# Edge sums of a graph network: register words of four rounds by one load

## The chip, the cores and the metric

The kernel runs on one core of one Trainium2 chip. The metric is the device time of one execution in microseconds (us). The kernel before takes 6732.95 us (median of three runs, 6726.06 to 6735.7); less is better.

## The reference

The kernel computes four graph layers over 50,000 nodes and 50,000 edges, 128 features each, all in float32. After every layer the result is added to the layer's input and normalised over the 128 features. `src` and `dst` are the ends of an edge; the edges come sorted by `dst`, and `dst` crowds at the low numbers (it is drawn as 50000 times the square of a uniform number).

- Layer 0 runs a two-layer perceptron on `x[src], x[dst]` for each edge and adds the results up at `dst`.
- Layer 1 is a pair of SAGE convolutions: the mean of the neighbours' rows at `dst`, and two products.
- Layer 2 is a pair of GCN convolutions: rows scaled by the roots of the degrees, added up at `dst`.
- Layer 3 is attention with eight heads: scores for each edge, a softmax over the edges of one source, weighted values added up at `dst`.

What the change touches is the step that all of them share, six times in the kernel:

```python
out = jax.ops.segment_sum(msg, dst, num_segments=n)   # out[dst[e]] += msg[e]
```

## The kernel before

Nodes and edges lie in reversed order, in 392 tiles of 128 nodes and 392 tiles of 128 edges. `aggregate` (L284) makes one edge sum: it walks through 784 steps, each of which pairs one tile of edges with one tile of nodes, in the order in which the sorted edges meet the nodes. A step is one TensorE product: a 128 x 128 matrix of zeros and ones (`onehot`: which edge belongs to which node) times the edge tile's rows, added into the PSUM bank of the node tile (`agg_bank`). Four steps are a *round*; there are 196 rounds, and a *turn* of the loop is four rounds. A product is shown in the trace as two weight loads and two matmuls, so a round is eight of each. At the start of a pass the nodes have few edges, and a round meets about 2.6 node tiles and 1.4 edge tiles; at its end a round is nearly all edge tiles.

The engines work on one round like this, each with its own order of instructions:

- GpSimd (POOL) or SyncE brings the rows of the edge tiles into `agg_msgs`, a ring of 16 tiles. In the first pass (`agg0`) the rows lie in order and SyncE loads four tiles with one DMA; in the passes `agg1` to `agg4` GpSimd gathers each tile with an indirect DMA (L385); in `agg5` SyncE loads the values and GpSimd gathers the softmax weights (L382).
- VectorE (DVE) builds the four matrices of a round in one instruction (L467) when the edge tiles have come, the bank has been filled, and the round four earlier is done. There are four sets of matrices.
- TensorE (PE) makes the four products (L522).
- ScalarE (ACT) waits until a group of four node tiles is complete (its step number is a word that it loads at L559), copies the bank out (L564, or L562 with a scale), fills it with the start values of a later group (L549), and issues the DMAs that store the one and fetch the next (L569, L542). There are four banks.

Which tile of the ring and which column of PSUM a step uses, and how many tiles and banks a round needs, depends on the data. A table on one partition holds these numbers: `k.places` has 8 words for each round (four slots, four columns), `k.needs` has 4 (tiles needed, banks needed, and two that `agg5` alone uses). TensorE and VectorE bring them into registers by `reg_load`, which shows in the trace as TENSOR_LOAD on the engine's sequencer (PEldq, DVEq): TensorE 8 words (L513), VectorE 2 words, in `agg5` 4 (L444). Each load is for the round that follows, and the sequencer takes up the next instruction of its engine after it.

Passes `agg1` to `agg4` have a second job beside the sums, in `quads` (L327): the first 100 rounds run alone (25 turns of a loop, called the head here); then 12 rounds written out and 21 turns of a second loop run with the second job's steps between the rounds (called the tail): in `agg1` and `agg3` transposes and products of the rows that are ready, in `agg2` and `agg4` a normalisation on VectorE. In the tail TensorE's load (`close`) comes after the second job's products. `agg0` and `agg5` have no second job, and all 49 turns are one loop. In `agg4` TensorE and VectorE also count the edges of each source, inside each round (L477, L478, L529).

Of the kernel before, what the change touches and what calls it, by code (L numbers as in the profile page):

```python
# [6 lines left out]
I32 = mybir.dt.int32  # L7
ALU = mybir.AluOpType
ACT = mybir.ActivationFunctionType
AX_X = mybir.AxisListType.X  # L10
ds = bass.ds
# [8 lines left out]
STEPS = NT + ET  # L20
Q = 4
# [9 lines left out]
RING = 16  # L31
BANKS = 4
GROUPS = NT // Q
SHIFT = 13
BIASES = ("L1_gnn_b1", "L1_gnn_b2", "L3_gnn_bo", "L0_gnn_b1", "L0_gnn_b2", "L3_gnn_bq", "L3_gnn_bk", "L3_gnn_bv")
CENTRED = ("L1_gnn_b2",)
EPS = 1e-5
# [87 lines left out]
class StepTables:  # L125
# [36 lines left out]
    def vector(self, dve):  # L162
# [26 lines left out]
        for q in range(4):  # L189

            rows = TQ - (q == 3)
            if q == 3:
# [7 lines left out]
        c.link(v.tensor_scalar(self.k.done_i[0:1, :].unsqueeze(2), self.last_step[0:1, :].rearrange("a (g q) -> a g q", q=Q)[:, :, Q - 1:Q],  # L200
                               float(1 + SHIFT), None, ALU.add))
        c.link(v.memset(self.k.done_i[0:1, GROUPS - 1:GROUPS], STEPS + SHIFT))
        dve.sem_inc(self.sm["tables_ready"], 1)
# [80 lines left out]
def aggregate(nc, k, name, table, rows_of_edges, out, before=None, scale=None, tally=None, weights=None, floor=False, beside=None, squares=None):  # L284
# [14 lines left out]
    with ExitStack() as ctx:  # L299
# [53 lines left out]
        with nc.Block() as block:  # L353
# [82 lines left out]
            @block.vector  # L436
            def _(dve):
                if before is None:
                    nc.vector.memset(first[:, :, :], 0.0).then_inc(sm["zeros"], 1)
                words = [dve.alloc_register(f"{name}_needs{q}") for q in range(4 if weights is not None else 2)]  # L440
                least = [dve.alloc_register(f"{name}_least{q}") for q in range(2)]

                def read_needs(at):
                    dve.reg_load(words, k.needs[0:1, at, 0:len(words)])  # L444
                    for to, of in zip(least, words):
                        dve.reg_alu(to, of, 1, ALU.max)

                read_needs(0)

                def quad(i, j):  # L450
                    arrived = dve.snap(least[0], min_val=1, max_val=ET)
                    ready = dve.snap(least[1], min_val=1, max_val=GROUPS)
                    dve.wait_ge(sm["arrived"], arrived)
                    if weights is not None:
                        dve.sem_inc(sm["pass_dve"], 1)
                        dve.wait_ge(sm["summed"], i * (4 * Q) + (j * Q + 5))
                        come = dve.snap(words[2], min_val=0, max_val=RING // Q - 1)
                        to = dve.snap(words[3], min_val=0, max_val=RING // Q + 3)
                        nc.vector.tensor_tensor(  # L459
                            weighted[:, :, :].rearrange("p (g q) (h d) -> p g (q h) d", q=Q, h=HEADS)[:, to, :, :],  # L460
                            msgs[:, :, :].rearrange("p (g q) (h d) -> p g (q h) d", q=Q, h=HEADS)[:, come, :, :],
                            weight[:, :, :].rearrange("p (g q) h -> p g (q h)", q=Q)[:, come, :].unsqueeze(2).to_broadcast([P, Q * HEADS, DH]),
                            ALU.mult).then_inc(sm["weighted"], 1)
                    dve.wait_ge(sm["ready"], ready)
                    dve.sem_inc(sm["pass_dve"], 1)
                    dve.wait_ge(sm["summed"], i * (4 * Q) + (j * Q + 1))
                    nc.vector.tensor_tensor(  # L467
                        onehot[:, j, :, :],
                        k.iota[:, 0:P].unsqueeze(1).to_broadcast([P, Q, P]),
                        k.rel[:, ds(i * (4 * Q) + j * Q, Q)].unsqueeze(2).to_broadcast([P, Q, P]),  # L470
                        ALU.is_equal).then_inc(sm["onehot"], 1)
                    read_needs(ds(i * 4 + (j + 1), 1))
                    if tally is not None:
                        dve.wait_ge(sm["tallied"], i * 4 + (j + 1))
                        for w in range(2):
                            at = i * 8 + (j * 2 + w)
                            nc.vector.tensor_scalar(hot_lo[:, j, w, :], k.iota[:, 0:P], tally[0][:, ds(at, 1)], None, ALU.is_equal)  # L477
                            last = nc.vector.tensor_scalar(hot_hi[:, j, w, :], k.iota[:, 0:NT], tally[1][:, ds(at, 1)], None, ALU.is_equal)  # L478
                        last.then_inc(sm["hot"], 1)

                quads(dve, quad, beside and beside.vector(dve), beside and beside.LAST)
                v, c = nc.vector, Chain(dve, sm["tally_c"])

                def count_out():
                    c.link(v.memset(one_row[:, :], 1.0))
                    c.link(v.tensor_scalar(below[:, :], k.iota[:, 0:P], k.pid[:, 0:1], None, ALU.is_gt))
                    c.link(v.tensor_tensor_scan(scan[:, :], one_row[:, :], counts[:, 0:NT], 0.0, ALU.mult, ALU.add))
                    dve.sem_inc(sm["tally_to_pe"], 1)
                    c.link(v.tensor_tensor(k.first_place[:, :], scan[:, :], counts[:, 0:NT], ALU.subtract))
                    dve.wait_ge(sm["tally_offset"], 1)  # L490
                    c.link(v.tensor_copy(offset[:, :], off[:, 0:1]))
                    c.link(v.tensor_scalar(k.first_place[:, :], k.first_place[:, :], offset[:, 0:1], None, ALU.add))

                if tally is not None:
                    dve.wait_ge(sm["tallied"], STEPS // Q + 4)
                    count_out()

            @block.tensor
            def _(pe):
                t = nc.tensor  # L500
                for u in range(BANKS):
                    t.matmul(bank[:, u * Q:(u + 1) * Q, :], k.zeros_b[0:1, 0:P], k.zeros_b[0:1, :], start=True, stop=True)\
                     .then_inc(sm["cleared"], 1)
                if tally is not None:
                    t.matmul(counts[:, 0:NT], k.zero_row[0:1, 0:P], k.zero_row[0:1, :], start=True, stop=True)
                    pe.sem_inc(sm["tallied"], 4)
                pe.sem_inc(sm["summed"], SHIFT)
                messages = weighted if weights is not None else msgs
                regs = [pe.alloc_register(f"{name}_place{q}") for q in range(2 * Q)]
                pe.reg_load(regs, k.places[0:1, 0, 0:2 * Q])  # L510

                def read_places(i, j):
                    pe.reg_load(regs, k.places[0:1, ds(i * 4 + (j + 1), 1), 0:2 * Q])  # L513

                def quad(i, j):
                    slot = [pe.snap(r, min_val=0, max_val=RING - 1) for r in regs[0:Q]]
                    column = [pe.snap(r, min_val=0, max_val=BANKS * Q - 1) for r in regs[Q:2 * Q]]
                    pe.wait_ge(sm["onehot"], i * 4 + (j + 1))
                    if weights is not None:
                        pe.wait_ge(sm["weighted"], i * 4 + (j + 1))  # L520
                    for q in range(Q):
                        t.matmul(bank[:, column[q], :], onehot[:, j, q, :], messages[:, slot[q], :], start=False, stop=True, skip_group_check=True)\  # L522
                         .then_inc(sm["summed"], 1)
                    if beside is None:
                        read_places(i, j)
                    if tally is not None:
                        pe.wait_ge(sm["hot"], i * 4 + (j + 1))
                        for w in range(2):
                            last = t.matmul(counts[:, 0:NT], hot_lo[:, j, w, :], hot_hi[:, j, w, :], start=False, stop=True, skip_group_check=True)  # L529
                        last.then_inc(sm["tallied"], 1)  # L530

                quads(pe, quad, beside and beside.tensor(pe), beside and beside.LAST, read_places)
                if tally is not None:
                    pe.wait_ge(sm["tally_to_pe"], 1)
                    t.matmul(off[:, 0:1], below[:, :], scan[:, NT - 1:NT], start=True, stop=True).then_inc(sm["tally_offset"], 1)
# [1660 lines left out]
def allocate(nc, ctx):  # L2196
    k = Core()

    def sb(name, shape, dt=F32):
        return ctx.enter_context(nc.sbuf_tensor(name, shape, dt))  # L2200
# [24 lines left out]
    k.src_row = sb("src_row_of", [P, ET], I32)  # L2225
    k.done_i = sb("done_i", [1, GROUPS], I32)
    k.left_i = sb("left_i", [1, GROUPS], I32)
    k.places = sb("places", [1, STEPS // Q + 1, 2 * Q], I32)
    k.needs = sb("needs", [1, STEPS // Q + 1, 4], I32)
    k.ones_b = sb("ones_b", [3, P], BF16)  # L2230
    k.zeros_b = sb("zeros_b", [1, Q * P], BF16)
    k.bias = sb("bias_parts", [3, len(BIASES), Q, C], BF16)
# [71 lines left out]
```

## Time and profile before

| | us |
|---|---|
| median of three runs | 6732.95 |
| the profiled execution | 6731.57 |
| its span, first to last instruction | 6730.0 |
| edge sums `agg0` (1117 to 1478 on the profile's clock) | 361 |
| `agg1` / `agg2` / `agg3` / `agg4` (head and tail) | 598 / 560 / 622 / 563 |
| `agg5` (5937 to 6470) | 533 |
| TENSOR_LOADs of TensorE / VectorE in the edge sums | 1182 / 1182 |

Busy shares over the whole span: TensorE's matmuls 67%, VectorE 65%, GpSimd 62%, its weight loads 53%, ScalarE 35%. No engine bounds the kernel as a whole, so the stages have to be read one by one. "PEld" is TensorE's weight load, "PEclk" the clock that TensorE was granted as a share of 2.4 GHz, "DMA share" the mean busy share of the 16 DMA engines. Register instructions are not counted as busy; the time that an engine idles because its sequencer is at work shows as "idle before", ended by "issue", and also where the profile names another engine that had long been done.

### The profile page before, as it was taken

To read this page: it belongs to the slowest core of one execution; us is meant where nothing else is said; L and a number is where in the kernel's file an instruction comes from. 1 tells how busy PE (TensorE), PEld (TensorE's weight loads), DVE (VectorE), ACT (ScalarE), POOL (GpSimd) and SP (SyncE) were. 2 spreads that over 40 slices of the span, in tenths; PEclk is the share of its full clock that TensorE was granted. 3 is DMA by queue.
4 is the path that set the end of the run, shared out by engine and by line. 5 is a ranking of instruction groups with operands and counts; after the bars stand their busy time and mean duration, and the time that the engine had idled before them with its cause. 6 is when DMAs were issued, how large, how long until landed. Compare 5 with 4: busy or idle time off the path is not lost. (4 is left out here: it accounts for less than half of the span.)

```text
span 6730.0 us, 128348 instructions
## 1 busy us (share of the span) xinstructions
PE 4537.1 (67%) x24989; PEld 3598.6 (53%) x24990; DVE 4374.5 (65%) x13348; ACT 2375.6 (35%) x6573; POOL 4191.5 (62%) x4446
## 2 busy tenths in 40 slices
PE   5777776669779966546787766566666676246567
PEld 3555554558668855436665544344444444145445
DVE  6877776347438744863787888666666666665358
ACT  2656655327542155215211631111111111022149
POOL 7777772005675767657555777677777777257730
PEclk8888887999889987558998876677777777577579
DMA  2222224769879977976898677322222222133368
GB/s 55 78 74 74 74 73 135 225 186 383 287 216 353 327 225 233 318 247 205 298 310 270 198 238 219 120 71 70 70 71 69 71 69 70 38 107 112 81 196 288
DMA packets 631224, 1145.00 MB, mean 170 GB/s; under 512 B 126508, under 2 KB 135236, under 8 KB 630724
## 3 DMA queue, kind: packets, MB, share of 16 engines
q1 hardware_dynamic: 328484, 599.11, 26.3%
q0 software_dynamic: 133280, 236.29, 13.8%
q10 hardware_dynamic: 169344, 308.36, 13.5%
q8 instruction: 36, 0.59, 0.0%
q14 instruction: 80, 0.66, 0.0%
HBM read 650.35 MB, written 492.93 MB: 170 GB/s over the span
## 5 line engine op out<-in xcount | busy, mean ns | idle before, releaser
L522 PE MATMUL agg_bank<-agg_msgs,agg_onehot 128*128 x7840 | 1369.3, 331 | 738.0 <-DVE agg_onehot L467 581.8
L522 PEld LDWEIGHTS agg_bank<-agg_msgs,agg_onehot 128*128 128x128 f32 x7840 | 1195.6, 234 | 954.5 <-issue 952.0
L385 POOL DMA_INDIRECT agg_msgs<-near,agg_rows x1176 | 1230.4, 1046 | 468.8 <-issue 297.0
L467 DVE TENSOR_TENSOR agg_onehot<-iota,rel 128x512 f32<-128x512 f32 x1176 | 810.7, 689 | 790.4 <-PE agg_bank L522 355.5
L564 ACT ACTIVATE agg_kept<-agg_bank 128x512 f32<-128x512 f32 x392 | 232.6, 593 | 1191.6 <-PE agg_bank L522 1188.0
L385 POOL DMA_INDIRECT agg_msgs<-y,agg_rows x392 | 397.0, 1013 | 215.8 <-PE agg_bank L522 113.0
L382 POOL DMA_INDIRECT agg_weight<-weights,agg_rows x392 | 411.2, 1049 | 117.3 <-issue 102.6
L1516 POOL DMA_INDIRECT mlp_xs<-in_x,mlp_rows x392 | 405.5, 1034 | 116.7 <-issue 115.7
L522 PE MATMUL agg_bank<-agg_weighted,agg_onehot 128*128 x1568 | 317.3, 373 | 223.6 <-DVE agg_onehot L467 193.8
L1837 POOL DMA_INDIRECT by_source<-score_line,score_places x392 | 388.2, 990 | 126.4 <-issue 117.3
L1516 POOL DMA_INDIRECT mlp_xd<-in_x,mlp_rows x392 | 388.6, 991 | 116.0 <-issue 111.8
L1826 POOL DMA_INDIRECT score_xd<-x,score_rows x392 | 387.1, 987 | 116.0 <-issue 116.0
L1826 POOL DMA_INDIRECT score_xs<-x,score_rows x392 | 379.7, 969 | 116.6 <-issue 109.7
L1865 PE MATMUL score_pSrc<-ident,score_xs 128*128 128x128 f32 x392 | 145.1, 382 | 435.4 <-issue 325.6
L1119 POOL TENSOR_SCALAR l_o<-l_z,l_rstd,l_shift 128x128 f32<-128x128 f32 x196 | 85.6, 439 | 554.4 <-DMA l_z<-sums 429.3
L522 PEld LDWEIGHTS agg_bank<-agg_weighted,agg_onehot 128*128 128x128 f32 x1568 | 280.8, 271 | 260.7 <-issue 260.2
L2039 DVE CUSTOM_DVE_ANT_0 score_look_sink<-score_look,score_hot_hi 128x392 f32<-128x392 f32 x392 | 222.0, 566 | 282.1 <-PE score_look L1887 280.1
L549 ACT ACTIVATE agg_bank<-agg_first 128x512 f32<-128x512 f32 x490 | 294.6, 601 | 137.2 <-DMA agg_first<-start 69.7
L1901 PE MATMUL score_pQV<-score_w_qv,score_xsT 128*128 128x256 f32 x784 | 338.2, 526 | 0.0
L1865 PEld LDWEIGHTS score_pSrc<-ident,score_xs 128*128 128x128 f32 x392 | 76.2, 194 | 470.6 <-issue 470.6
L459 DVE TENSOR_TENSOR agg_weighted<-agg_msgs,agg_weight x196 | 136.4, 696 | 284.8 <-SPq L418 178.3
L1964 ACT ACTIVATE score_key<-score_pK 128x512 f32<-128x512 f32 x98 | 58.5, 597 | 698.8 <-PE score_pK L1902 698.8
(358 smaller groups left out, 11598.4 us busy)
## 6 DMA issues: line engine op xcount, KB each, us to landing
sums<-agg_kept ACTq DMA_DIRECT2D x490, 256.0 KB, 2.3
agg_first<-start ACTq DMA_DIRECT2D x294, 256.0 KB
messages<-mlp_m SPq DMA_DIRECT2D x98, 256.0 KB
agg_first<-in_x ACTq DMA_DIRECT2D x98, 256.0 KB
agg_msgs<-messages SPq DMA_DIRECT2D x98, 256.0 KB, 2.9
l_z<-sums SPq DMA_DIRECT2D x98, 256.0 KB, 4.7
x<-l_o POOLq DMA_DIRECT2D x98, 256.0 KB
near<-l_near_o SPq DMA_DIRECT2D x98, 256.0 KB
```

The lines of the kernel that those rows point to most:

```text
L382: pool.indirect_dma_start(weight[:, j, :], None, weights[:, :], bass.IndirectOffsetOnAxis(ap=rows[:, third, j:j + 1], axis=0)).then_inc(sm ...
L385: pool.indirect_dma_start(msgs[:, j, :], None, table[:, :], bass.IndirectOffsetOnAxis(ap=rows[:, third, j:j + 1], axis=0)).then_inc(sm[f"g ...
L467: nc.vector.tensor_tensor(onehot[:, j, :, :], k.iota[:, 0:P].unsqueeze(1).to_broadcast([P, Q, P]), k.rel[:, ds(i * (4 * Q) + j * Q, Q)].un ...
L522: t.matmul(bank[:, column[q], :], onehot[:, j, q, :], messages[:, slot[q], :], start=False, stop=True, skip_group_check=True)\
L549: a.activation(to, first[:, u, :, :], ACT.Copy).then_inc(sm["ready"], 1)
L564: last = a.activation(kept[:, u, :, :], bank[:, u * Q:(u + 1) * Q, :], ACT.Copy)
L1516: pool.indirect_dma_start(to[:, b, q, :], None, x[:, :], bass.IndirectOffsetOnAxis(ap=rows[:, half, which, at + q:at + q + 1], axis=0)).th ...
L1826: pool.indirect_dma_start(to[:, b, q, :], None, x3[:, :], bass.IndirectOffsetOnAxis(ap=rows[:, half, which, at + q:at + q + 1], axis=0)).t ...
L1837: pool.indirect_dma_start(by_source[:, :], bass.IndirectOffsetOnAxis(ap=places[:, b, q:q + 1], axis=0), line[:, b, q, :], None).then_inc(s ...
L1865: t.transpose(pSrc[:, q, :], xs[:, u, q, :], k.ident[:, :])
L1901: t.matmul(pQV[:, q, :], xsT[:, u % 2, q, :], w_qv[:, :], start=False, stop=True, skip_group_check=True)
L2039: v.tensor_tensor_reduce(out=look_sink[:, q, :], in0=look[:, 0:NT], in1=hot_hi[:, u % 2, q, :], scale=1.0, scalar=0.0, op0=ALU.mult, op1=A ...
```

## The change

Both engines load the words of four rounds at once: TensorE 32 words into 32 registers, VectorE 16 into 16, once ahead of the loop and then at the last round of each turn (j == 3) for the whole turn that follows. Round j uses its own eight (or four) registers. VectorE now loads all four words of a round in every pass. The two `max` operations that keep VectorE's numbers at 1 or more move from behind the load to the start of each round. The tables get three more rows of zeros at their end. Products, waits, semaphores and DMAs are the same.

```diff
-                words = [dve.alloc_register(f"{name}_needs{q}") for q in range(4 if weights is not None else 2)]
+                words = [dve.alloc_register(f"{name}_needs{q}") for q in range(4 * AHEAD)]
...
-                def read_needs(at):
-                    dve.reg_load(words, k.needs[0:1, at, 0:len(words)])
-                    for to, of in zip(least, words):
+                dve.reg_load(words, k.needs[0:1, 0:AHEAD, :])
+
+                def quad(i, j):
+                    for to, of in zip(least, words[4 * j:4 * j + 2]):
                         dve.reg_alu(to, of, 1, ALU.max)
...
-                    read_needs(ds(i * 4 + (j + 1), 1))
+                    if j == AHEAD - 1:
+                        dve.reg_load(words, k.needs[0:1, ds(i * 4 + AHEAD, AHEAD), :])
...
-                regs = [pe.alloc_register(f"{name}_place{q}") for q in range(2 * Q)]
-                pe.reg_load(regs, k.places[0:1, 0, 0:2 * Q])
+                regs = [pe.alloc_register(f"{name}_place{q}") for q in range(2 * Q * AHEAD)]
+                pe.reg_load(regs, k.places[0:1, 0:AHEAD, :])
 
                 def read_places(i, j):
-                    pe.reg_load(regs, k.places[0:1, ds(i * 4 + (j + 1), 1), 0:2 * Q])
+                    if j == AHEAD - 1:
+                        pe.reg_load(regs, k.places[0:1, ds(i * 4 + AHEAD, AHEAD), :])
```

## Rows read from the trace of the kernel before

**Rows 1.** Windows by stage: us, busy of PE, PEld, DVE, ACT, POOL, PEclk, DMA.

```profile
1117.00:1478.00 361.00, 237.84 (x1568) 202.80 (x1568) 134.96 (x195) 115.32 (x194) 0.00 (x0) 0.95 0.67 208
1778.00:1989.00 211.00, 145.19 (x802) 129.70 (x803) 70.55 (x102) 106.43 (x305) 163.29 (x163) 0.81 0.68 206
1989.00:2376.00 387.00, 359.04 (x2712) 316.02 (x2711) 302.36 (x463) 61.03 (x177) 240.91 (x246) 0.98 0.96 329
3217.00:3631.00 414.00, 332.23 (x2054) 259.60 (x2055) 340.69 (x727) 61.02 (x177) 237.57 (x247) 0.96 0.92 305
5937.00:6470.00 533.00, 316.77 (x1567) 280.59 (x1568) 253.96 (x391) 114.47 (x191) 412.44 (x410) 0.68 0.36 98
```

**Rows 2.** Timeline of TensorE's weight loads in agg0: start, length, idle before.

```profile
1253.81 0.97 PEld L522 LDWEIGHTS agg_bank<-agg_msgs,agg_onehot 128*128 128x128 f32 x8 [0.94 <-issue]
1255.44 0.97 PEld L522 LDWEIGHTS agg_bank<-agg_msgs,agg_onehot 128*128 128x128 f32 x8 [0.67 <-issue]
1257.55 0.97 PEld L522 LDWEIGHTS agg_bank<-agg_msgs,agg_onehot 128*128 128x128 f32 x8 [1.14 <-issue]
```

**Rows 3.** L513 and L516 on TensorE's sequencer, one round: ns min/median/max, starts.

```profile
L513 PEldq FUSED_REGOPS  x1: 51/51/51, 1250.8 to 1250.8; - x1
L513 PEldq TENSOR_LOAD <-places x1: 590/590/590, 1250.9 to 1250.9; - x1
L516 PEldq FUSED_REGOPS  x1: 172/172/172, 1251.5 to 1251.5; - x1
```

**Rows 4.** TENSOR_LOADs by line: one word twice, DVE agg0, DVE agg5, PE.

```profile
L559 ACTq TENSOR_LOAD <-done_i x588: 276/348/1706, 1119.2 to 6428.6; - x196
L378 POOLq TENSOR_LOAD <-left_i x490: 283/295/1402, 1767.3 to 6448.2; - x164
L444 DVEq TENSOR_LOAD <-needs x197: 521/528/1305, 1110.6 to 1475.2; - x197
L444 DVEq TENSOR_LOAD <-needs x197: 339/344/806, 5927.7 to 6467.0; - x197
L513 PEldq TENSOR_LOAD <-places x1176: 587/594/2841, 1117.8 to 6469.0; - x196
```

**Rows 5.** A stretch of agg0 at half clock: its window, and L513 in it.

```profile
1176.90:1180.30 3.40, 3.40 (x16) 3.40 (x17) 0.69 (x1) 1.08 (x2) 0.00 (x0) 0.50 0.72 249
L513 PEldq TENSOR_LOAD <-places x2: 593/593/593, 1177.5 to 1179.1; - x2
```

**Rows 6.** ScalarE in agg0: L564 in 1142:1230, two of its timeline, L559 between.

```profile
L564 ACT ACTIVATE agg_kept<-agg_bank x31: 597/597/598, 1142.3 to 1229.5; 128x512 f32<-128x512 f32 x31
1250.82 0.60 ACT L564 ACTIVATE agg_kept<-agg_bank 128x512 f32<-128x512 f32 x1 [2.00 <-PE agg_bank L522]
1253.45 0.60 ACT L564 ACTIVATE agg_kept<-agg_bank 128x512 f32<-128x512 f32 x1 [1.39 <-PE agg_bank L522]
L559 ACTq TENSOR_LOAD <-done_i x1: 469/469/469, 1252.7 to 1252.7; - x1
L559 ACTq SEQ_ASSERT  x1: 18/18/18, 1253.4 to 1253.4; - x1
```

**Rows 7.** ScalarE's groups in the last rounds of agg0, 1400:1478: busy, idle before.

```profile
L564 ACT ACTIVATE agg_kept<-agg_bank 128x512 f32<-128x512 f32 x11 | 6.6, 597 | 70.1 <-PE agg_bank L522 70.1
```

**Rows 8.** GpSimd's gathers by line, head of agg1 and all of agg5.

```profile
L385 POOL DMA_INDIRECT agg_msgs<-near,agg_rows x153 | 160.8, 1051 | 47.7 <-issue 36.4 <-PE agg_bank L522 8.6 <-DMA agg_msgs<-near,agg_rows 2.7
L382 POOL DMA_INDIRECT agg_weight<-weights,agg_rows x386 | 405.5, 1050 | 114.2 <-issue 99.6 <-PE agg_bank L522 13.9 <-POOL agg_rows L367 0.8
```

**Rows 9.** Tails of agg1 and agg3: one load of L513 each, the weight loads behind.

```profile
L513 PEldq TENSOR_LOAD <-places x1: 592/592/592, 2147.9 to 2147.9; - x1
2150.02 0.97 PEld L522 LDWEIGHTS agg_bank<-agg_msgs,agg_onehot 128*128 128x128 f32 x8
L513 PEldq TENSOR_LOAD <-places x1: 899/899/899, 3392.5 to 3392.5; - x1
3394.30 0.86 PEld L522 LDWEIGHTS agg_bank<-agg_msgs,agg_onehot 128*128 128x128 f32 x7 [0.27 <-issue]
```

**Rows 10.** Waits of TensorE in the tails of agg1 and agg3: us, times, longest.

```profile
PE l1p_pT L725 <- DMA l1p_h<-h: 15.9, 23, 2.2
PE l2p_pT L981 <- DMA l2p_s<-sums: 51.9, 50, 2.4
```

More of the change, by code:

```diff
@@ L34 @@
 SHIFT = 13
+AHEAD = 4
 BIASES = ("L1_gnn_b1", "L1_gnn_b2", "L3_gnn_bo", "L0_gnn_b1", "L0_gnn_b2", "L3_gnn_bq", "L3_gnn_bk", "L3_gnn_bv")
@@ L439, in _ @@
                     nc.vector.memset(first[:, :, :], 0.0).then_inc(sm["zeros"], 1)
-                words = [dve.alloc_register(f"{name}_needs{q}") for q in range(4 if weights is not None else 2)]
+                words = [dve.alloc_register(f"{name}_needs{q}") for q in range(4 * AHEAD)]
                 least = [dve.alloc_register(f"{name}_least{q}") for q in range(2)]
-                def read_needs(at):
-                    dve.reg_load(words, k.needs[0:1, at, 0:len(words)])
-                    for to, of in zip(least, words):
+                dve.reg_load(words, k.needs[0:1, 0:AHEAD, :])
+                def quad(i, j):
+                    for to, of in zip(least, words[4 * j:4 * j + 2]):
                         dve.reg_alu(to, of, 1, ALU.max)
-                read_needs(0)
-                def quad(i, j):
                     arrived = dve.snap(least[0], min_val=1, max_val=ET)
@@ L456, in quad @@
                         dve.wait_ge(sm["summed"], i * (4 * Q) + (j * Q + 5))
-                        come = dve.snap(words[2], min_val=0, max_val=RING // Q - 1)
-                        to = dve.snap(words[3], min_val=0, max_val=RING // Q + 3)
+                        come = dve.snap(words[4 * j + 2], min_val=0, max_val=RING // Q - 1)
+                        to = dve.snap(words[4 * j + 3], min_val=0, max_val=RING // Q + 3)
                         nc.vector.tensor_tensor(
@@ L508, in _ @@
                 messages = weighted if weights is not None else msgs
-                regs = [pe.alloc_register(f"{name}_place{q}") for q in range(2 * Q)]
-                pe.reg_load(regs, k.places[0:1, 0, 0:2 * Q])
+                regs = [pe.alloc_register(f"{name}_place{q}") for q in range(2 * Q * AHEAD)]
+                pe.reg_load(regs, k.places[0:1, 0:AHEAD, :])
                 def read_places(i, j):
-                    pe.reg_load(regs, k.places[0:1, ds(i * 4 + (j + 1), 1), 0:2 * Q])
+                    if j == AHEAD - 1:
+                        pe.reg_load(regs, k.places[0:1, ds(i * 4 + AHEAD, AHEAD), :])
                 def quad(i, j):
-                    slot = [pe.snap(r, min_val=0, max_val=RING - 1) for r in regs[0:Q]]
-                    column = [pe.snap(r, min_val=0, max_val=BANKS * Q - 1) for r in regs[Q:2 * Q]]
+                    slot = [pe.snap(r, min_val=0, max_val=RING - 1) for r in regs[j * (2 * Q):j * (2 * Q) + Q]]
+                    column = [pe.snap(r, min_val=0, max_val=BANKS * Q - 1) for r in regs[j * (2 * Q) + Q:(j + 1) * (2 * Q)]]
                     pe.wait_ge(sm["onehot"], i * 4 + (j + 1))
@@ L2227, in allocate @@
     k.left_i = sb("left_i", [1, GROUPS], I32)
-    k.places = sb("places", [1, STEPS // Q + 1, 2 * Q], I32)
-    k.needs = sb("needs", [1, STEPS // Q + 1, 4], I32)
+    k.places = sb("places", [1, STEPS // Q + AHEAD, 2 * Q], I32)
+    k.needs = sb("needs", [1, STEPS // Q + AHEAD, 4], I32)
     k.ones_b = sb("ones_b", [3, P], BF16)
```

## The prediction

> **What bounds the kernel now.** I read the page first: no engine is over 67% busy, so a sum over the whole span says nothing, and the six edge sums have to be taken one by one. Next came the windows by stage [rows 1]: the five rows tell, for each, which engine or the DMA share is near full. Then, inside a stage, the timeline and the sequencer's own instructions, because a TENSOR_LOAD counts as no busy time.
>
> In `agg0` nothing is near full: weight loads 203 of 361 us, VectorE 135, ScalarE 115, DMA share 0.67, clock 0.95. The timeline of the weight loads [rows 2] shows why. Eight loads of a round take 0.97 us, then TensorE idles 0.67 to 1.14 us, and "issue" ends it. Rounds start 1.63 us apart within a turn and 2.11 us apart where the loop turns (1255.44 to 1257.55). In the idle time the sequencer is at L513 [rows 3]: from 1250.8, when it prepares the load, to 1251.5, when L516 begins, it is 0.75 us with the register load, 0.59 of them the load itself. So `agg0` is bound by TensorE's sequencer. An undisturbed turn is 3 x 1.63 + 2.11 = 7.0 us; the 49 turns take 361 us, 7.37 each. The 0.37 us between are loads that came late: L513's median is 0.59 us but its longest 2.84 [rows 4].
>
> In the head of `agg1` (those of `agg2` to `agg4` look the same) GpSimd is the bound: 153 gathers, 160.8 us busy and 47.7 us before them, together 208.5 of 211 us [rows 8]. Of the 47.7, 36.4 are "issue", 0.3 us at each gather. `agg5` is the same from end to end: 405.5 + 114.2 = 520 of 533 us.
>
> In the tails of `agg1` and `agg3` the DMA share is 0.96 and 0.92 with TensorE 359 of 387 and 332 of 414 us busy [rows 1], and TensorE waits for loaded rows 15.9 and 51.9 us [rows 10]. Those of `agg2` and `agg4` run on VectorE and GpSimd, with TensorE under 65% busy by the windows.
>
> **The change part by part.** *What a long load costs.* The trace has no load of 16 or 32 words. One word takes 0.28 us at best on ScalarE and on GpSimd; two words on VectorE 0.528; four words there 0.344, less than two; eight on TensorE 0.594 [rows 4]. I read this as four neighbouring words being fetched together for about the price of one, and two such fetches one after the other making 0.594. Then 32 words are eight fetches. From four words to eight the step is 0.594 - 0.344 = 0.25 us, so 0.594 + 6 x 0.25 = 2.09; with no fixed part it is 4 x 0.594 = 2.38, which is also the upper end, since four of today's loads bring the same words. The lower end is 0.59, if everything beyond eight words came free. I take 2.2, between the two readings that follow the rows. For VectorE's 16 words: 0.344 at the low end, 4 x 0.344 = 1.38 at the high one, 1.2 taken.
>
> *`agg0`, TensorE.* In three rounds of a turn the 0.75 us at L513 go: 1.63 - 0.75 = 0.88 us of sequencer. The array itself then needs about as long: eight weight loads stand (0.97 - 0.19) / 7 = 0.11 apart, 0.89 us a round. The fourth round keeps its load and its branch and grows by 2.2 - 0.59: 2.11 + 1.61 = 3.72. The late arrivals I leave at 0.37 us a turn, as the same words are fetched. The new turn: 3 x 0.89 + 3.72 + 0.37 = 6.76 us, 0.61 less than 7.37. So most of what the three rounds gain (2.2 us) goes into the fourth.
>
> That full gain needs ScalarE to keep up. It empties a bank, fills it, issues two DMAs and loads a word. From 1250.82 to 1253.45 is 2.63 us, and the later one began right behind L559's check at 1253.4, so it waited for nothing but its own sequencer [rows 6]. In 1142 to 1230 it empties 31 banks, one each (1229.5 - 1142.3) / 30 = 2.91 us: only 0.28 us over its own pace. In those 87 us TensorE does 47 rounds of 1.84 us, 0.64 banks each, so ScalarE allows 0.64 x 2.63 = 1.68 us a round at best, and TensorE's new 6.76 / 4 = 1.69 is no better: each engine's late loads then hold the other. For the first 62 rounds (to 1230) I take under half of the 0.15 us a round: 62 x 0.06 = 4 us. Later ScalarE is free: 11 banks in 78 us at the end [rows 7]. The other 134 rounds, 33.5 turns, give 33.5 x 0.61 = 20 us. Together -24, bounds: 0 if ScalarE or the arrivals take it all, and with a load of 0.59 us a turn of 5.2 us, which ScalarE would allow only late in the pass, about -60.
>
> *The sequencer and the queue.* At L513 nothing behind the load is taken up before it ends: L516 starts at 1251.5, 1250.9 + 0.59 [rows 3]. The Trainium skill states in "Advanced Engine Details and Errata", section "Sequencer Loop", that other engine instructions can be read and queued while a control instruction executes. By that rule the load would lie under the products, `agg0` would gain nothing and the sum would be 6733 - 2 + 7 = 6738; the trace disagrees here, as the weight loads idle 0.67 us and more around each one.
>
> *Heads and `agg5`.* GpSimd's 208.5 of 211 us stay [rows 8]. What a faster TensorE can take from them is the 8.6 us in which they waited for TensorE, less the 0.3 us that each gather pays anyway. I take -2 us for the four heads and `agg5` together; bounds 0 and -48 (all of those waits gone, 4 x 8.6 + 13.9). VectorE's loads and its `max` operations, as many as before but now at the start of a round, lie under GpSimd's pace as well: 0.
>
> *Tails.* Three loads in four vanish and the fourth is 1.6 us longer. In `agg1` a load ends at 2147.9 + 0.59 = 2148.5, and the round's first weight load follows at 2150.02, 1.5 us later; in `agg0` the sequencer needs 0.4 us for that (1251.5 to 1251.90), so 1.1 us are spare and 0.5 us of the 1.6 come out late, once a turn, 21 turns: 10 us if nothing covers it. In `agg3` it is 3394.30 - 3393.4 = 0.9, 0.5 spare, 1.1 late: 23 us [rows 9]. The cover is the DMA: it is 0.96 and 0.92 busy, and TensorE already waits 52 us in `agg3` for rows [rows 10]; a late product waits less. I take a fifth of the 33, +7. VectorE there is 302 of 387 us busy, about 3.5 us spare a turn of 16; its load grows by 0.7 us in one round and goes in three: 0.
>
> *Sum.* 6731.6 (profiled) - 24 - 2 + 7 = 6713 us. The median of the runs is 1.4 us above that execution: 6714.
>
> **The rivals.**
>
> *The long load is cheap* (0.6 to 1.2 us). For it: four words cost no more than one. Against it: eight cost nearly twice four. `agg0` gives about -60, the tails nothing: 6733 - 60 - 2 = 6671.
>
> *The gain is eaten.* ScalarE holds the first half of `agg0` and TensorE's clock the rest. TensorE would now work in bursts, 4 x 0.89 = 3.6 us of products and then a pause of about 3. In `agg0` the clock falls to 0.50 in places after a pause: in 1176.9 to 1180.3 a round takes 8 x 0.2125 = 1.7 us, twice as long, and two register loads lie under the products unseen [rows 5]. If every burst ran so, a turn would be 4 x 1.7 = 6.8 us with the long load under it, the 0.37 us of lateness too: hardly better than now when a part of the pause shows, 7.2. The Trainium skill has this as a rule in "TensorE: Matmul & The Clock Gate", section "A second HAM failure mode: psum-queue depth-cycling": short idle times between groups of matmuls make the clock swing and cost throughput; in this trace the clock of `agg0` averages 0.95 and that of the head of `agg1`, where TensorE idles more, 0.81 [rows 1]. With 7.2 us in the later 33.5 turns `agg0` gives 33.5 x 0.17 = -6, the first part -2 and the tails +3: 6728. That the load is still made in pieces of eight words, one behind the other, ends here too.
>
> *The long load is late where TensorE cannot spare it.* Place: the first weight load behind it in the tails of `agg1` and `agg3`. Price: the 10 + 23 us above, and where loads are disturbed as the one shown of `agg3` is (0.90 us, half more than 0.59), 2.2 grows by half too, another 1.1 us in each of its 21 turns: 33 + 23 = 56. It decides if TensorE and not the DMA sets the pace of the tail. Then 6733 - 26 + 56 = 6763. Against it stand the waits for rows.
>
> **How the numbers follow.** The forecast has 0.50, the cheap load 0.12, the eaten gain 0.20, the late load 0.18. About 13.5 us (0.2%) is what a measurement of this kernel can tell from no change. The forecast's own range is 6700 to 6728; two thirds of it lie under 6719.5, a third within. So faster 0.33 + 0.12 = 0.45, the same 0.17 + 0.20 = 0.37, slower 0.18. For 8 in 10 the range ends at the middle of the cheap load, 6670, and at 6752, which leaves two thirds of the late load out: 0.06 + 0.12.
>
> **What would show it.** TENSOR_LOADs of L513's successor: 6 x 49 = 294 and six ahead of the loops, median 2.2 us (0.6 would make the cheap load right, 2.4 and many late ones the late load); VectorE's about 1.2. In `agg0`, weight loads of four rounds 0.9 us apart and then a pause near 3; its 361 us fall to about 337, more in the second half than in the first; a clock under 0.8 there would mean the eaten gain. Heads and `agg5` within 2 us of now, GpSimd still full. The tails of `agg1` and `agg3` 0 to 10 us longer; 20 or more, with TensorE's idle ended by "issue" once a turn, makes the forecast wrong, and so does an `agg0` that stays at 361.

## The result, and the profile after

The changed kernel takes 6766.11 us (median of five runs, 6753.73 to 6780.31), beside 6735.7 us (five runs, 6726.06 to 6738.14) of the kernel before on the same chip. The ratio is 1.0049, with a 95% interval of 1.0033 to 1.0066: slower, where 6714 us was forecast. The profiled execution is the fastest of the five (6753.73 us, span 6751.6), so what its trace shows adds up to +21.6 us, not to the +30 of the medians.

The windows by stage, in the order of [rows 1]: `agg0`, head and tail of `agg1`, tail of `agg3`, `agg5`. The columns are the window, its length, the busy time of PE, PEld, DVE, ACT and POOL, the granted clock, the DMA share and GB/s.

```profile
1117.00:1446.00 329.00, 226.37 (x1563) 216.60 (x1564) 130.55 (x196) 115.05 (x192) 0.00 (x0) 0.87 0.73 228
1747.00:1958.00 211.00, 139.17 (x804) 128.62 (x805) 67.64 (x103) 107.43 (x310) 158.28 (x166) 0.78 0.68 209
1958.00:2389.00 431.00, 369.64 (x2711) 325.15 (x2711) 297.50 (x462) 59.86 (x174) 236.79 (x244) 0.95 0.90 295
3243.00:3660.00 417.00, 318.29 (x2053) 255.26 (x2052) 337.20 (x727) 61.25 (x178) 237.47 (x247) 0.97 0.91 303
5973.00:6493.00 520.00, 303.07 (x1568) 278.20 (x1568) 246.78 (x390) 114.59 (x192) 398.82 (x410) 0.70 0.37 100
```

`agg0` is 31 us shorter and `agg5` 13; the head of `agg1` and the tail of `agg3` stand almost still. The loss is in the third row: the tail of `agg1` is 44 us longer, with the DMA share down from 0.96 to 0.90 and the same number of weight loads. A second loss is in the tail of `agg2`, which [rows 1] did not show: from round 112 to the end of the pass 336.7 us in place of 319.6.

The loads, in the place of [rows 4] (TENSOR_LOADs by line: ns min, median, max): TensorE's in all loops, VectorE's, then TensorE's in `agg0` and in 2036 to 2299, a part of `agg1`'s tail.

```profile
L512 PEldq TENSOR_LOAD <-places x294: 2141/2545/5072, 1120.6 to 6491.2; - x147
...
L470 DVEq TENSOR_LOAD <-needs x294: 1101/1436/3941, 1118.2 to 6489.4; - x147
...
L512 PEldq TENSOR_LOAD <-places x48: 2196/2497/3209, 1120.6 to 1437.7; - x48
...
L512 PEldq TENSOR_LOAD <-places x15: 2495/3418/5072, 2034.6 to 2296.0; - x15
```

Undisturbed, 32 words take 2.14 to 2.20 us and 16 words 1.10, so a load costs by its words. In `agg1`'s tail none is undisturbed (2.50 us at least), and over all loops TensorE's median is 2.55.

A turn of `agg0` (timeline of weight loads, as in [rows 2]): four rounds in one group of 32, then one pause.

```profile
1200.63 3.65 PEld L521 LDWEIGHTS agg_bank<-agg_msgs,agg_onehot 128*128 128x128 f32 x32 [1.83 <-issue]
1207.84 5.28 PEld L521 LDWEIGHTS agg_bank<-agg_msgs,agg_onehot 128*128 128x128 f32 x32 [3.56 <-issue]
```

The first group takes 3.65 us at a granted clock of 1.00, and the pause behind it is 3.56 us. The second takes 5.28 us, with a granted clock of 0.68 over the group, and the pause behind it is 2.11 us; `agg0`'s mean clock is 0.87 in place of 0.95.

One turn of `agg1`'s tail, in the place of [rows 9]: the load, and the weight loads around it.

```profile
L512 PEldq TENSOR_LOAD <-places x1: 5072/5072/5072, 2108.1 to 2108.1; - x1
```

```profile
2107.97 0.97 PEld L733 LDWEIGHTS l1p_pN<-l1p_w,l1p_hT 128*128 128x128 f32 x8
2109.06 0.09 PEld L737 LDWEIGHTS l1p_pS<-bias_parts,ones_b 3*128 3x128 bf16 x1
2109.38 0.97 PEld L739 LDWEIGHTS l1p_pS<-l1p_w,l1p_hT 128*128 128x128 f32 x8 [0.23 <-issue]
2114.05 1.78 PEld L521 LDWEIGHTS agg_bank<-agg_msgs,agg_onehot 128*128 128x128 f32 x8 [3.70 <-issue]
```

This is the longest load. It begins at 2108.1, when the array still has 2.25 us of the second job before it (to 2110.35). It ends at 2113.2; 0.9 us later the first product of the next turn begins. The array has idled 3.70 us, and its next eight weight loads take 1.78 us in place of 0.97 (from 2114.05 to 2119.3 the granted clock is 0.50). The other turns look the same: in 20 of the 21 the first product begins 0.88 to 0.92 us after the load's end (before, never less than 1.08). The matrices of that round had been ready for 1.7 us or more in all 21 turns, so VectorE and the rows of the edges did not hold it.

The waits of rounds 112 to 168 (14 turns), first before, then after (engine and line, waited for, us in total, times, longest):

```profile
PEld l1p_pT L725 <- issue: 13.0, 14, 2.4
...
PE l1p_pT L725 <- DMA l1p_h<-h: 11.6, 15, 2.2
```

```profile
...
POOL agg_msgs L386 <- PE agg_bank L521: 90.4, 27, 8.1
PEld agg_bank L521 <- issue: 37.6, 14, 3.9
...
DVE l1p_near_o L760 <- PE l1p_pN L733: 28.3, 15, 5.2
PE agg_bank L521 <- issue: 25.5, 11, 3.5
```

Before, TensorE waits for rows, and little (0.2 us ahead of L740, now L739, stays in both); now it idles once a turn ahead of L521, ended by "issue", 2.7 us each time, and GpSimd and VectorE wait for TensorE. That is the sign which the prediction named for its own fall.

### The profile page after: what moved, and what is told of

Same layout as the page of the kernel before. It is cut to its first block and busy times, and to the rows that moved or that the text cites. A ratio compares the mean times of both kernels' runs of the same rounds, so it can differ in the third digit from the quotient of the medians.

```text
span 6751.6 us, 124760 instructions
## 1 busy us (share of the span) xinstructions
PE 4449.0 (66%) x24989; PEld 3606.5 (53%) x24990; DVE 4331.1 (64%) x13348; ACT 2372.1 (35%) x6573; POOL 4188.0 (62%) x4446
## 5 line engine op out<-in xcount | busy, mean ns | idle before, releaser
L521 PE MATMUL agg_bank<-agg_msgs,agg_onehot 128*128 x7840 | 1312.3, 331 | 837.1 <-DVE agg_onehot L464 598.3
L521 PEld LDWEIGHTS agg_bank<-agg_msgs,agg_onehot 128*128 128x128 f32 x7840 | 1204.2, 238 | 973.2 <-issue 968.5
L383 POOL DMA_INDIRECT agg_weight<-weights,agg_rows x392 | 397.4, 1014 | 117.6 <-issue 96.1
L521 PE MATMUL agg_bank<-agg_weighted,agg_onehot 128*128 x1568 | 303.3, 370 | 224.6 <-DVE agg_onehot L464 178.8
L521 PEld LDWEIGHTS agg_bank<-agg_weighted,agg_onehot 128*128 128x128 f32 x1568 | 278.5, 273 | 250.2 <-issue 249.6
```

The source lines that it names most:

```text
L383: pool.indirect_dma_start(weight[:, j, :], None, weights[:, :], bass.IndirectOffsetOnAxis(ap=rows[:, third, j:j + 1], axis=0)).then_inc(sm ...
```

## The experiments

Two causes were to be told apart. Theory A: TensorE's load of 32 words ends too late in the tails, above all in `agg1`. Theory B: VectorE's load is what costs. The table gives, for each profiled execution, the change of a stage against the profile before; "112+" is from round 112 to the end of the pass.

| kernel | agg0 | agg1, 112 to 168 | agg2, 112+ | agg3, 112 to 168 | agg5 | ratio, 95% interval |
|---|---|---|---|---|---|---|
| after | -31 | +39 | +17 | +2 | -13 | 1.0049 (1.0033 to 1.0066) |
| e1_pe_four | -28 | +43 | +1 | +19 | 0 | 1.0049 (1.0033 to 1.0064) |
| e2_dve_four | -3 | +11 | +17 | +3 | -14 | 1.0005 (0.9996 to 1.0015) |
| e3_plain_four | -29 | 0 | +3 | -1 | -15 | 0.9941 (0.9928 to 0.9955) |
| e4_two | -28 | +7 | +7 | -2 | -6 | 0.9941 (0.9926 to 0.9956) |
| e5_two_plain | -29 | +4 | +1 | +1 | -18 | 0.9930 (0.9915 to 0.9945) |
| e6_spare_load | +1 | +4 | +1 | +1 | 0 | 1.0006 (0.9992 to 1.0019) |
| e7_spared | -29 | +14 | 0 | +9 | -10 | 0.9970 (0.9959 to 0.9981) |
| e8_long_kept | +1 | +51 | +1 | +6 | +2 | 1.0089 (1.0071 to 1.0107) |
| e10_three_kept | +2 | +12 | +6 | -1 | 0 | 1.0023 (1.0008 to 1.0038) |
| e9_gap_kept | +1 | +5 | +8 | -2 | -1 | 1.0008 (0.9996 to 1.0020) |
| e11_gap_closed | +1 | +6 | +9 | +3 | -1 | 1.0013 (1.0003 to 1.0022) |

One profile a kernel: where a stage was left as before, it came out 0 to +6 us in `agg1`'s column and +1 to +6 in `agg2`'s. Less than that is no finding. The profiled executions of e1, e2 and e4 took 15, 12 and 9 us more than the median of their runs, that of e3 13 less.

**Which engine's load (e1, e2).** The change for one engine alone.

```diff
 # e1: TensorE four rounds a load, VectorE one; e2: the other way round
+ahead = 4   # the one engine
+ahead = 1   # the other
```

> TensorE loads the words of four rounds by one load, VectorE loads them round by round as before the change. Theory A (TensorE's long load ends too late in the tails): agg0 about 31 us shorter as in the changed kernel, rounds 112 to 168 of agg1 35 to 45 us longer and agg2's tail about 10 longer, in all 15 to 35 us slower than before. Theory B (VectorE's long load holds the second job): agg0 30 us shorter, tails within 5 us of before, in all 25 to 35 us faster than before.

> VectorE loads the words of four rounds by one load, TensorE round by round as before the change. Theory A: nothing in agg0 and under 8 us in any tail, in all within 10 us of before. Theory B: rounds 112 to 168 of agg1 about 40 us longer, agg2's tail about 15 longer, in all 45 to 60 us slower than before.

e1: 6768.49 us, e2: 6737.64 us. `agg0`'s gain and the loss in `agg1` are TensorE's; the loss in `agg2` and the gain in `agg5` are VectorE's. Both theories are right, each in one pass: A for `agg1`, B for `agg2`, though B had expected 40 us in `agg1` too, where VectorE alone shows 11.

**Where, and how many rounds (e3, e4).** e3 loads four rounds at once only in the passes without a second job; e4 loads two rounds at once everywhere.

```diff
+ahead = 4 if beside is None else 1   # e3, both engines
+ahead = 2                            # e4, both engines
```

> Both engines load four rounds at once in agg0 and agg5 alone, which have no second job; agg1 to agg4 load round by round as before the change. Both theories: agg0 about 31 us shorter and agg5 5 to 13 us shorter as in the changed kernel, agg1 to agg4 as before: 6690 to 6705 us, a ratio of 0.994 to 0.996. If the loss came from something that the whole kernel shares, not from the tails, it stays slower than before.

> Both engines load two rounds at once in every pass: TensorE 16 words, VectorE 8. If a load costs 0.25 to 0.3 us for each four words, TensorE's takes 1.1 to 1.2 us undisturbed. Theory A: that is about what agg1's tail has to spare (1.1 us), so its rounds 112 to 168 grow by 0 to 12 us in place of 39, while agg0 keeps about half of the gain, 12 to 20 us: in all 0 to 20 us faster than before. If the loss goes with the words in registers or with the shape of the code and not with the length of one load, agg1 is 39 us longer here too.

6693.54 and 6693.5 us. Taking the four-round load out of `agg1` to `agg4` turns a loss of 30 us into a gain of 40. Loads of 16 words, twice a turn, bring nearly the same `agg0` (-28, where 12 to 20 had been expected) and cost next to nothing in `agg1`.

**The clock in `agg0` (e5).** TensorE two rounds a load, VectorE four, in `agg0` and `agg5` only.

```diff
+ahead = 2 if beside is None else 1   # TensorE
+ahead = 4 if beside is None else 1   # VectorE
```

> The kernel before, but in agg0 and agg5 alone (the passes without a second job) TensorE loads the words of two rounds by one load and VectorE those of four; agg1 to agg4 load round by round as before. It parts two readings of what TensorE's clock took from agg0. If the long burst and pause of four rounds a load cost nothing (the four-round load there alone gave 6693.5, two rounds everywhere gave agg0 -28), agg0 is -28 again, agg5 -13, the rest as before: 6733 - 28 - 13 = 6692, between 6687 and 6697. If the lower clock of the four-round load (0.88 to 0.95 in agg0) costs time, agg0 here is shorter than 332 us by 4 or more and the kernel is under 6689. If two loads a turn cost more than one, agg0 is longer and the kernel is over 6697.

6689.84 us, the fastest kernel of this study; its interval overlaps those of e3 and e4. Its `agg0` (window, as above):

```profile
1121.00:1452.00 331.00, 205.87 (x1566) 187.78 (x1567) 129.90 (x195) 115.06 (x192) 0.00 (x0) 0.98 0.73 227
```

The clock is back at 0.98, and `agg0` takes 331 us, no less than with 0.87 in the changed kernel. By itself this leaves open whether the second load of a turn took what the clock gave back. The changed kernel's own trace settles it: from round 60 on, the 13 turns whose group takes 5.0 us or more last 6.59 us in the mean, the other 20 last 6.68. The load runs on while a slow group is worked off, and the pause behind it is so much shorter. The lower clock cost `agg0` nothing that shows.

**The load by itself (e6, e8, e10).** e6 was to add a load of 24 words in `agg1`'s tail to the kernel before, into registers that nobody reads.

```diff
+if name == "agg1" and j == 3:
+    eng.reg_load(spare[0], k.places[0:1, 0:3, :])
```

> The kernel before, with loads round by round everywhere; in the tail of agg1 alone TensorE makes one more load of 24 words into registers that nobody reads, right after its load in the last round of each turn. Theory A (TensorE's long load ends too late for the next products, and the array sets the pace there, not the DMA): the stretch of agg1 from round 112 to 168 grows by 35 to 45 us as in the changed kernel, all other stages stay as before: 6768 to 6778. Rival (the DMA covers the load, and the changed kernel lost the time through the registers of four rounds, the order of the max operations or VectorE's load): that stretch grows by under 10 us and the kernel stays under 6745.

6738.81 us. The trace holds no load of this line, whose words nobody reads. So e6 says nothing on theory A; it is another run of the kernel before, and shows how far two profiles of the same work differ (the row in the table). e8 asks the question again with words that are used: 32 words in round 3 (the next turn's rounds 0 and 3 use theirs), and loads of 8 words in rounds 0 and 1. e10 does it with 24.

```diff
 # agg1, TensorE; long = 4 in e8, 3 in e10
+if j == 3:
+    pe.reg_load(many, k.places[0:1, ds(i * 4 + 4, long), :])
+elif j + 1 != long - 1:
+    pe.reg_load(regs, k.places[0:1, ds(i * 4 + (j + 1), 1), :])
```

> The kernel before, but in agg1 TensorE loads 32 words in the last round of each turn, for the whole next turn, and still makes loads of 8 words in the first two rounds of a turn for the rounds behind them (only the third round's load is gone). VectorE and all other passes are as before. Theory A (the long load itself ends too late for the next products): agg1 from round 112 to 168 is 35 to 50 us longer, 6768 to 6783 in all. Rival (the loss comes from three rounds without a load, which run through the ready rows in a burst and then wait for the DMA): with two of the three loads kept, that stretch grows by under 15 us and the kernel stays under 6750.

> As the run before, with 24 words in place of 32 (the words of three rounds), and loads of 8 words in the first and third round of a turn. It asks how the loss grows with the length of the load: 16 words twice a turn cost 6.5 us in agg1 between rounds 112 and 168 (28 loads, 0.23 us each), 32 words once a turn 43 us (14 loads, 3 us each). If each word past a cover of about 16 comes out late, 24 words lie between: 10 to 25 us in that stretch, 6743 to 6758 in all. If the loss is a step that only a pause of a certain length brings (the clock that falls behind it), it is either under 7 or over 35.

e8: 6792.99 us, `agg1` 61 us longer as a whole. The loads in its tail (14 turns, as above), the long one and the short ones, and its waits:

```profile
L531 PEldq TENSOR_LOAD <-places x14: 2536/4452/5294, 2050.8 to 2307.4; - x14
...
L533 PEldq TENSOR_LOAD <-places x28: 588/594/1137, 2039.2 to 2300.1; - x28
```

```profile
...
PEld agg_bank L543 <- issue: 44.7, 15, 3.9
```

Theory A stands: one long load a turn is the loss, with two of the three short ones kept, and with VectorE as before; it is a little more than the 35 to 50 us expected. The rival (three rounds without a load) falls. e10: 6744.15 us, +12 in the stretch and +10 in all of `agg1`, inside what was expected of 24 words. So the loss grows steeply with the length: 16 words twice a turn +2 in all of `agg1`, 24 words +10, 32 words +44 to +61. What the array idles ahead of a turn is the load, plus 0.88 us to the first product, less the work that was still queued when the load began. From the means of the 21 turns this gives 3.49 + 0.88 - 1.76 = 2.61 us in the changed kernel, 4.20 + 0.88 - 2.22 = 2.86 in e8 and 2.58 + 0.88 - 2.19 = 1.27 in e10, and 2.61, 2.86 and 1.27 were measured.

**Both losses undone (e7).** The changed kernel with TensorE round by round in `agg1` and VectorE round by round in `agg2`.

```diff
+ahead = 1 if name == "agg1" else 4   # TensorE
+ahead = 1 if name == "agg2" else 4   # VectorE
```

> The changed kernel, but TensorE loads round by round in agg1 and VectorE round by round in agg2; all else loads four rounds at once. If the loss is TensorE's load in agg1 (theory A, 40 us) and VectorE's in agg2 (theory B, 17 us) and these add: 6766 - 40 - 17 = 6709, between 6700 and 6715, and the tails of agg1 and agg2 are within 5 us of the kernel before. VectorE's load of four rounds stays in agg1, where it alone cost about 10: if it costs that with TensorE's load gone as well, the kernel is near 6719. If one loss was hidden behind the other, or a later stage takes up what is saved, the kernel stays over 6730.

6716.7 us, 49 less than the changed kernel. The tail of `agg2` is as before. In `agg1` +14 stays, near the +11 of e2, where VectorE alone loads four rounds. Both lie beyond the 0 to +6 of an untouched stage, so a smaller loss there is VectorE's; it was not looked into further. `agg3` shows +9 with the same code as in the changed kernel, which shows +2; that was not settled either.

**VectorE's load in `agg2` (e9, e11).** GpSimd's gathers set the pace in that tail, and they get longer. Line by line, GpSimd's gathers there: before, after, then e9 (count, busy, mean ns, idle before).

```profile
L385 POOL DMA_INDIRECT agg_msgs<-near,agg_rows x208 | 219.4, 1055 | 87.8 <-issue 52.6 <-PE agg_bank L522 30.6 <-DMA agg_msgs<-near,agg_rows 4.6
```

```profile
L386 POOL DMA_INDIRECT agg_msgs<-near,agg_rows x208 | 237.1, 1140 | 85.4 <-issue 57.3 <-PE agg_bank L521 23.5 <-DMA agg_msgs<-near,agg_rows 4.6
```

```profile
L386 POOL DMA_INDIRECT agg_msgs<-near,agg_rows x208 | 220.2, 1059 | 92.8 <-issue 52.5 <-PE agg_bank L539 35.3 <-DMA agg_msgs<-near,agg_rows 4.9
```

The timelines of VectorE and GpSimd show why (start, length). Before, with a register load behind the one-hot instruction L467, the next wide instruction, L890, begins 0.15 us after its end:

```profile
2708.30 0.68 DVE L467 TENSOR_TENSOR agg_onehot<-iota,rel 128x512 f32<-128x512 f32 x1
...
2708.46 1.34 POOL L385 DMA_INDIRECT agg_msgs<-near,agg_rows  x1 [0.30 <-issue]
...
2709.13 0.69 DVE L890 TENSOR_TENSOR l1n_o<-l1n_z,l1n_factor 128x512 f32<-128x512 f32 x1
```

After, with no load between the one-hot and the same instruction, now L889:

```profile
2765.56 0.68 DVE L464 TENSOR_TENSOR agg_onehot<-iota,rel 128x512 f32<-128x512 f32 x1
...
2765.71 1.95 POOL L386 DMA_INDIRECT agg_msgs<-near,agg_rows  x1 [0.30 <-issue]
...
2766.16 0.68 DVE L889 TENSOR_TENSOR l1n_o<-l1n_z,l1n_factor 128x512 f32<-128x512 f32 x1
```

A gather that meets no wide instruction takes 0.95 us. One that begins under a wide one ends 0.82 us after that one's end (2708.98 + 0.82 = 2709.80), and after the second one's end where two follow each other without a gap (2766.84 + 0.82 = 2767.66). A short gap lets the gather in: before, 21 gathers met a second wide instruction that began 0.05 to 0.79 us after the first one's end, and none took more than 1.35 us. Counted over the tail, 2 gathers began under a pair without a gap before and 25 after; those 25 take 1.85 us in the mean, those held by one 1.22. By this count 25 x 0.63 = 16 us of the 17 would be theirs. e9 puts short loads back between the two, beside the load of four rounds; e11 loads round by round, but behind the second job.

```diff
 # e9, agg2: a load of the next round's two words behind the one-hot, in rounds 0 to 2
+elif early:
+    dve.reg_load(early, k.needs[0:1, ds(i * 4 + (j + 1), 1), 0:2])
 # e11, agg2: the round's own load behind the second job
-                    read_needs(ds(i * 4 + (j + 1), 1))
+                quads(dve, quad, ..., late_needs if name == "agg2" else None)
```

> The kernel before, but in agg2 VectorE loads the 16 words of four rounds in the last round of a turn, as in the changed kernel, and keeps a load of two words in each of the other three rounds, in the place where the round's own load stood (between the one-hot instruction and the second job); these two words are the ones used. TensorE and all other passes are as before. Theory B1 (in agg2's tail the load between two wide VectorE instructions was a pause in which GpSimd's gather could go on; without it the gather is held through both): the tail of agg2 is back within 5 us of the kernel before, gathers there mean under 1080 ns, 6733 to 6738 in all. Theory B2 (the long load makes the next round's one-hot late): the tail keeps the 17 us, gathers over 1120 ns, about 6750.

> The kernel before, with VectorE's loads of two words round by round as before; in agg2 alone the load moves from between the one-hot instruction and the second job to behind the second job. So the two wide VectorE instructions stand one behind the other in every round, and no load is longer than before. Theory B1 (gathers that begin under the first wide instruction are then held through the second too: 25 of 207 in the changed kernel's tail, 1.85 us each in place of 1.22): 20 to 40 gathers of agg2's tail are held through both, their mean there is over 1110 ns, and the tail is 10 to 20 us longer: 6743 to 6753. Theory B2 (the long load makes the one-hot late): there is no long load, gathers stay under 1080 ns and the tail within 4 us of the kernel before, 6733.

e9: 6739.78 us; the gathers are back at 1059 ns, with 2 that began under such a pair, as B1 said, but the tail keeps 8 of its 17 us, where B1 had 5 at most. e11: 6742.08 us, tail +9; its gathers mean 1070 ns, so B1's 1110 was missed. 11 gathers began under a pair without a gap, where 20 to 40 were expected, and 7 of them were held through both (1.94 us); but the tail is longer without any long load, which B2 excludes. So gathers held twice are a part of `agg2`'s loss, about half by e9. The other half was not explained; with +6 in a tail that nothing touched (e10), it may be smaller than 8.

## Why the prediction was wrong, by its own steps

**The long load.** 2.2 us was forecast from four words and eight; undisturbed loads take 2.14 to 2.20, VectorE's 1.10 to 1.17 where 1.2 was taken. This step held for an undisturbed load, and the rival of the cheap load fell with it. It did not hold for the loads in the tails, whose mean is 3.46 us in `agg1`, 3.6 in `agg2` and 2.46 in `agg3`; the median of all, 2.55, is past the 2.4 that the prediction had named as a sign of the late load. Loads of 8 words were stretched there before as well (means 0.78, 1.01 and 0.98 us in place of 0.59), but not in the same order, and the sum of the forecast took 2.2 everywhere.

**`agg0`.** Forecast -24, measured -31. The turn was forecast at 6.76 us and takes 329 / 49 = 6.72; at full clock the rounds of a group begin 0.89 us apart, as was worked out. That the first 60 rounds, where ScalarE has much to do, gain less is right: 6.8 us, 0.11 a round, beside 0.18 later. Only the size was off; 4 and 20 had been put in. The rival of the eaten gain was right about the falling clock and wrong about what it takes: the time did not follow (e5, and the turns of `agg0` themselves). The rule of the Trainium skill that stood beside it ("TensorE: Matmul & The Clock Gate", section "A second HAM failure mode: psum-queue depth-cycling") says that short pauses between groups of products make the clock swing and cost throughput. The trace agrees with the first half (0.87 in place of 0.95), and of the second `agg0` shows nothing.

**Heads and `agg5`.** Forecast -2. `agg5` gave -13, with VectorE's part alone (e2 -14, e1 0). The step took GpSimd's gathers as fixed at 1050 ns, and that was what moved:

```profile
L383 POOL DMA_INDIRECT agg_weight<-weights,agg_rows x386 | 391.6, 1015 | 114.6 <-issue 93.0 <-PE agg_bank L521 20.9 <-POOL agg_rows L368 0.7
```

Against [rows 8], 386 x 0.035 = 13.5 us. 150 gathers took over 1.0 us before, 104 after. About as many begin under one of VectorE's two wide instructions (204 and 193 of all 392), but more of them so near its end that they take under 1.0 us (53 and 88). It is the hold of `agg2`, here with a gain; that the load's place does it in `agg5` was not tested by itself. Of the heads, that of `agg4` got 7.5 us longer (e1, TensorE alone, +5); the cause stayed open.

**The tails: the step that failed.** Forecast +7: 33 us of late products in `agg1` and `agg3`, four fifths covered by the DMA. Measured +42 in `agg1`'s tail and +1.5 in `agg3`'s. Three terms were off.

First, the spare time. The prediction read 1.5 us from the end of a load to the first weight load, and took 0.4 us of it as needed. In a turn's last round the branch is in between, and in 20 of the 21 turns after the change the first product comes no sooner than 0.88 us behind the load. The spare is 0.6 us, the lateness at 2.2 us 1.0: 21 us for 21 turns, not 10.

Second, the length. With 3.46 us in place of 2.2 the lateness is 2.3 us a turn, 48 us. The trace shows what the array idled between its last queued weight load and the first one of the next round: 0.25 us a turn before, summed over four rounds, and 2.63 after. The turn went from 16.58 to 18.70 us, 2.12 x 21 = 44.5 us.

Third, the cover. The argument was that a late product waits less for rows. Rounds 0 to 2 of a turn did get faster (from 12.30 to 11.61 us, three rounds together), and round 3 went from 4.27 to 7.09: 59 us lost, 15 given back. A quarter was covered, not four fifths, because there was little to cover with: TensorE had waited 15.9 us for rows in all [rows 10], under one microsecond a turn. Where the clock did not fall, round 0 took 3.62 us like rounds 1 and 2 behind it: the array ran without a pause and had no more to give back. The DMA share of 0.96 was read as "the DMA sets the pace", where TensorE's own waits, in the same trace, said that the DMA just kept up. In 9 of the 21 turns the clock then fell, and the round behind the pause took 5.3 us in place of 3.6; without that, up to 9 x 1.7 = 15 us more would have come back.

In `agg3` the same load cost next to nothing (+2), for a reason that the prediction had in hand: its loads of 8 words came late already [rows 9], 0.35 to 0.49 us in each of four rounds, 1.57 a turn; the one long load pauses the array for 1.70. Four small latenesses were exchanged for one large one. Where VectorE loads round by round beside it (e1), the same loads of TensorE mean 3.42 us there, the pause is 2.67, and the stretch is 19 us longer: the exchange is even only at the shorter load. Why the loads are longer there stayed open.

**VectorE in the tails at nothing.** Costed by its spare time a turn, in `agg1`, with a load of 1.2 us; the loads take 2.0 us in the mean in `agg1`'s tail and 2.2 in `agg2`'s. `agg2` lost 17 us through GpSimd, which waits for VectorE without a semaphore, in the gather itself. No view of idle time shows that; the mean duration of the gathers does.

**The late load as a rival.** Its mechanism is what happened in `agg1`: products that come late, TensorE and not the DMA at the limit. Its 6763 us lie close to the measured time, but by another sum: it had 23 us and a stretched load in `agg3`, where nothing was lost, and too little in `agg1`.

## What to carry to other kernels

Joining loads pays where an engine's sequencer is the bound (`agg0`: 31 us), and costs where the engine has only a short queue of work to run on: add to the load's length, as it is in that stage under its own traffic, what passes until the first product (0.88 us at the end of a turn here), compare the sum with the time from the load's start to the end of the queued work (in `agg1`'s tail mostly 1.7 to 2.3 us), and choose the size for each stage (e5). A busy share near 1 is no cover; the wait of the engine in question is. And where GpSimd's gathers set the pace, look at what VectorE runs when they begin before moving anything on VectorE.

## What the runs showed of the hardware

- A TENSOR_LOAD of TensorE costs by its words: 8, 16 (e4) and 32 words take 0.59, 1.13 and 2.20 us undisturbed, about 0.27 us for each four.
- The same load stretches in some stages: 32 words to 5.07 us in `agg1`'s tail, where the DMA share is 0.90. There the six that ran while ScalarE loaded its word took 4.3 us in the mean, the other fourteen 3.1; in `agg3`'s tail 2.9 and 2.3. Whether one load holds the other was not tested, nor what stretches the rest.
- A gather that begins under a VectorE `tensor_tensor` of 128x512 ends 0.82 us after it, however long it has stood, and a gap of 0.05 to 0.79 us between two of them let it go on (21 gathers, none over 1.35 us). The four `scalar_tensor_tensor` of 128x128 behind L889 hold it little: in `agg2`'s tail after the change the 28 gathers that begin under them take 1.02 us in the mean and 1.15 at most, beside 0.95. The Trainium skill states in "SBUF — State Buffer", section "Who interferes with whom", that a VectorE instruction with two inputs in SBUF contends with a GpSimd instruction that reads SBUF, and that the ports which they share are an exclusive lock. The wide instructions agree with it here, in `agg2` with 25 gathers of 1.85 us; the smaller ones, which have two inputs in SBUF as well, hardly do.
- A lower clock need not show in the time: in the changed kernel's `agg0`, turns with a slowed group last 6.59 us, the others 6.68.
